# One transformer block on eight cores: own tiles as whole rows, a bias row turned by TensorE, and another order of the last statistics

## Chip, cores and metric

The kernel runs on the eight cores of one Trainium2 chip, each with its own copy of the program and no exchange between them. The metric is the device time of the slowest core in microseconds (us).

## The reference

```python
def _L0_attn_ref(x, Wqkv, bqkv, Wo, bo):
    qkv = jnp.einsum('bsc,cf->bsf', x, Wqkv) + bqkv        # C = 1024, d = 256
    q, k, v = (qkv[:, :, 0], qkv[:, :, 1], qkv[:, :, 2])   # after reshape(B, S, 3, d)
    attn = jax.nn.softmax(jnp.einsum('bqd,bkd->bqk', q, k) * scale, axis=-1)
    out = jnp.einsum('bqk,bkd->bqd', attn, v)
    return jnp.einsum('bqd,dc->bqc', out, Wo) + bo
...
x = L0_attn_x                                              # (1, 2048, 1024) f32
x = x + _layernorm(_L0_attn_ref(_layernorm(x), Wqkv, bqkv, Wo, bo))
x = x + _layernorm(_L0_ffn_ref(_layernorm(x), W_gate, W_up, W_down))   # F = 2752
return x
```

## The kernel before

Each core owns 256 of the 2048 rows (two tiles of 128 rows; the inputs are turned for each core so that its own rows come first). All matrix work keeps f32 accuracy by splitting an operand into a high part in the fp32r type (ScalarE, `L423`, `L562` and others) and a low part, the rest (VectorE or GpSimd, `L284`, `L630`), and by adding three products, high by high, high by low, low by high (`L930` to `L932`).

The stages on TensorE are these. After a warm-up (`L943`), the core's own two tiles are normalised (VectorE `norm_own`, `L694`, into `xn_own`) and transposed (`L936`); q comes from them by wq in three rounds, two with `wq_high` (`L964`) and one with `wq_low` (`L969`), which GpSimd makes (`L387`). Then g = (q) (centred wk), so that the scores of all 2048 rows are a product of g with raw x; the scores run in four blocks of 512 rows, and each block in four pieces of x transposed ("chunks" 0 to 15, two of the eight groups of 128 columns each). Chunks 0 to 3 come from transposes on TensorE, chunks 4 to 15 are loaded through a ring of six buffers: `load_xt(j)` for j from 6 on waits until TensorE has used chunk j - 6. ScalarE makes a chunk's high part (`high_piece`), and its low part is made by GpSimd for the chunks in `POOL_PIECES` and by VectorE for the others (`low_piece`, `L284`). Chunk j lies in buffer j mod 6, so chunk 12 is in buffer 0 and chunk 13 in buffer 1.

Beside this each of the 16 row tiles of x is loaded (`load_rows`), VectorE takes its statistics (`x_stats_of`, `L638` and `L640`), GpSimd makes from them the reciprocal standard deviations (`x_rstd_of`, `L370` to `L373`, four tiles at a time), TensorE spreads those over all partitions (`rstd_row(b)`, `L1027`) and VectorE multiplies the scores with them (`scale_scores`). rstd_row(2) stands after the first six products of block 3 and rstd_row(3) after twelve more. VectorE also makes the low parts of the row tiles (`row_low`, `L650`), which the weighted sum of rows needs. Softmax, the projections, two layer norms and the feed-forward part with its 33 weight items follow.

The order on each engine is written out by hand; an engine runs its list in order and waits at semaphores. All transfers are issued by SyncE, in the order of its list, on one queue. At the start that is: the four halves of the two own tiles (`L317`), two halves of wq, two of wkt, bqkv as 128 rows of 24 bytes (`L322`), row tiles 2 and 3, chunks 4 and 5, row tiles 4 to 9; then chunk 6, row tile 10, chunk 7, row tile 11 and so on to chunk 11 and row tile 15, then chunks 12 to 15.

Of the kernel before, what the change touches and what calls it, by code (L numbers as in the profile page):

```python
# [63 lines left out]
POOL_PIECES = (5, 7, 9, 11, 13)  # L64
# [21 lines left out]
def transformer_block(nc, x, xt, wq, wkt, wv, wo, bqkv, bo, wffn, out):  # L86
# [34 lines left out]
    first_scale = at("first_scale", 201, [BLOCK])  # L121
    probs_t = [at("probs_t0", 96, [2, TILES, P], F32R), at("probs_t1", 144, [2, TILES, P], F32R)]
# [71 lines left out]
    own_loaded = [[sem(f"own_loaded{t}_{h}") for h in range(HALF)] for t in range(QT)]  # L194
    x_loaded = {t: sem(f"x_loaded{t}") for t in range(QT, TILES)}
    wq_loaded = [sem(f"wq_loaded{h}") for h in range(HALF)]
    wkt_loaded = [sem(f"wkt_loaded{d}") for d in range(KD)]
    bqkv_loaded = sem("bqkv_loaded")
# [39 lines left out]
    def cols(i, width=P):  # L238
        return slice(i * width, (i + 1) * width)
# [63 lines left out]
    with nc.Block() as block:  # L303

        @block.sync
        def _(sp):
# [8 lines left out]
            for t in range(QT):  # L315
                for h in range(HALF):
                    sp.dma_start(rows_raw[:, t, cols(h, BANK)], x[cols(t), cols(h, BANK)]).then_inc(own_loaded[t][h], 16)  # L317
            for h in range(HALF):
                sp.dma_start(wq_raw[:, 4 * h:4 * h + 4, :], wq[:, 4 * h:4 * h + 4, :]).then_inc(wq_loaded[h], 16)
            for d in range(KD):  # L320
                sp.dma_start(wkt_raw[:, d, :], wkt[:, d, :]).then_inc(wkt_loaded[d], 16)
            sp.dma_start(bqkv_sb[:], bqkv[:, :, :]).then_inc(bqkv_loaded, 16)  # L322
# [4 lines left out]
            for t in range(4, 10):  # L327
                load_rows(t)
            for j in range(RING, XT):
                load_xt(j)  # L330
                if j - RING < 6:
                    load_rows(10 + j - RING)
# [25 lines left out]
        def _(pool):  # L358
# [36 lines left out]
            low_piece(pool, "pool", 13)  # L395
# [9 lines left out]
        def _(act):  # L405
# [61 lines left out]
            act.wait_ge(bqkv_loaded, 16)  # L467
# [157 lines left out]
        def _(dve):  # L625
# [6 lines left out]
            def x_stats_of(t):  # L632
                if t >= QT:
                    dve.wait_ge(x_loaded[t], 16)
                for h in range(HALF):
                    if t < QT:
                        dve.wait_ge(own_loaded[t][h], 16)
                    dve.bn_stats(x_stats[:, t % (2 * TPB), h, :], rows_raw[:, t, cols(h, BANK)]).then_inc(x_stats_done, 1)  # L638
                dve.wait_ge(x_stats_done, HALF * (t + 1))
                dve.bn_aggr(x_moments[:, :, t], x_stats[:, t % (2 * TPB), :, :]).then_inc(x_moments_done, 1)  # L640
# [76 lines left out]
            dve.wait_ge(bqkv_loaded, 16)  # L717
# [44 lines left out]
            low_piece(dve, "dve", 12)  # L762
            x_stats_of(14)
            x_stats_of(15)
            low_piece(dve, "dve", 14)
# [162 lines left out]
        def _(pe):  # L928
# [29 lines left out]
            for part, ready in ((HIGH, first_high), (LOW, first_low)):  # L958
                pe.wait_ge(ready, 2 * QT)
                for h in range(HALF):  # L960
                    pe.wait_ge(wq_highed, h + 1)
                    for d in range(KD):
                        for k in range(4 * h, 4 * h + 4):
                            pe.matmul(ps[:, 4 + d, 0:OWN], wq_high[:, k, cols(d)], xt_own(part, k), start=part == HIGH and k == 0, stop=False)  # L964
            for h in range(HALF):
                pe.wait_ge(wq_lowed, h + 1)
                for d in range(KD):
                    for k in range(4 * h, 4 * h + 4):
                        last = pe.matmul(ps[:, 4 + d, 0:OWN], wq_low[:, k, cols(d)], xt_own(HIGH, k), start=False, stop=k == KC - 1)  # L969
                    if h == 1:  # L970
                        last.then_inc(q_ready, 1)
# [12 lines left out]

            first_columns(2)
# [313 lines left out]
```

## Time and profile before

| | |
|---|---|
| median of the 2 runs shown | 357.97 us (352.28 and 363.66) |
| profiled execution | 337.7 us |
| its span, slowest core (core 5) | 335.9 us |
| TensorE busy | 320.0 us (95%) |
| VectorE busy | 206.4 us (61%) |
| ScalarE busy | 145.7 us (43%) |
| GpSimd busy | 36.2 us (11%) |
| moved by DMA | 55.81 MB, 166 GB/s over the span |

The profile is of one execution on core 5, the slowest of the eight; the trace also holds the other cores, and a row is of core 5 unless its group says otherwise. Busy time is the union of an engine's instructions, and those of TensorE overlap their successors: products of 128x512 start some 0.23 us apart and are each shown with 0.39. What ended an idle time stands in brackets behind a row.

### The profile page before, as it was taken

What the parts mean: (1) busy time and instruction counts of PE and PEld (TensorE: products, weight loads), DVE (VectorE), ACT (ScalarE), POOL (GpSimd) and SP (SyncE); (2) the same over time, 40 slices, a digit from 0 to 9 for tenths busy, and PEclk for the clock granted to TensorE, in tenths of its full rate; (3) what the DMA queues carried; (4) which work ended last, traced back from release to release, by engine and by line L of the source; (5) the groups of instructions that cost most, each with busy time, mean ns of one, the idle gap of its engine ahead of it and who ended that gap; (6) DMA issues with size and microseconds to landing.
All of it is one profiled execution on the core that took longest, in us unless ns stands there. A gap on an engine that the chain in (4) does not pass through costs nothing.

```text
span 335.9 us, 3779 instructions; the slowest of 8 cores (331.7 to 335.9 us)
## 1 busy us (share of the span) xinstructions
PE 320.0 (95%) x1528; PEld 264.8 (79%) x1528; DVE 206.4 (61%) x257; ACT 145.7 (43%) x162; POOL 36.2 (11%) x46
## 2 busy tenths in 40 slices
PE   6499999999999999999999999999999999999991
PEld 6399888868888878778788887888888988887780
DVE  2839899997989658579604686453561766503002
ACT  1457555745864271472214664451533554401001
POOL 2420444550000001003300000000000000000000
PEclk9669999999999999999999999999999999999998
DMA  7997699701634561950029981934806996200101
GB/s 166 278 311 243 198 276 280 253 2 39 211 102 149 185 191 33 297 235 0 0 55 325 302 321 31 329 140 149 285 5 246 262 296 215 109 0 2 63 0 62
DMA packets 12000, 55.81 MB, mean 166 GB/s; under 512 B 1360, under 2 KB 2384, under 8 KB 7888
## 3 DMA queue, kind: packets, MB, share of 16 engines
q1 hardware_dynamic: 11984, 55.58, 51.6%
q8 instruction: 12, 0.20, 0.3%
q14 instruction: 4, 0.03, 0.0%
HBM read 54.53 MB, written 1.05 MB: 165 GB/s over the span
## 4 chain that ended last, share of the span: by engine, by line
PE 75%; DVE 11%; DMA 7%; ACT 2%; issue 2%; POOL 1%; SPq 0%; POOLq 0%; DVEq 0%
PE ps L930 23%; PE ps L932 22%; PE ps L931 22%; DMA w_raw<-wffn 6%; DVE scalars L638 5%; PE ps L936 3%; PE ps L964 2%; DMA rows_raw<-x 1%; PE ps L1143 1%; DVE xt_low L284 1%; DVE xn_own L694 1%; ACT w_high L562 1%; DVE rows_low L650 1%; DVE scalars L640 1%; POOL scalars L372 1%
## 5 line engine op out<-in xcount | busy, mean ns | idle before, releaser
L630 DVE TENSOR_TENSOR w_low<-w_raw,w_high 128x2048 fp32r<-128x2048 f32 (+1 forms) x33 | 74.1, 2254 | 27.1 <-ACT w_high L562 26.8
L562 ACT CAST w_high<-w_raw 128x2048 fp32r<-128x2048 f32 (+1 forms) x33 | 61.9, 1886 | 48.6 <-DMA w_raw<-wffn 48.5
L930 PE MATMUL ps<-w_high,n_t 128*128 128x512 f32 (+1 forms) x176 | 69.1, 392 | 0.2 <-DVE n_t L630 0.2
L932 PE MATMUL ps<-w_high,n_t 128*128 128x512 f32 (+1 forms) x176 | 67.8, 385 | 0.0
L931 PE MATMUL ps<-w_low,n_t 128*128 128x512 f32 (+1 forms) x176 | 67.7, 385 | 0.0
L930 PEld LDWEIGHTS ps<-w_high,n_t 128*128 128x128 f32 x176 | 33.1, 188 | 6.4 <-DVE n_t L630 0.6
L932 PEld LDWEIGHTS ps<-w_high,n_t 128*128 128x128 f32 x176 | 33.0, 188 | 6.4
L931 PEld LDWEIGHTS ps<-w_low,n_t 128*128 128x128 f32 x176 | 33.1, 188 | 5.9
L930 PE MATMUL ps<-w_high,h_t 128*128 128x512 f32 x88 | 35.2, 400 | 0.0
L931 PE MATMUL ps<-w_low,h_t 128*128 128x512 f32 x88 | 34.3, 390 | 0.0
L932 PE MATMUL ps<-w_high,h_t 128*128 128x512 f32 x88 | 34.3, 389 | 0.0
L377 POOL TENSOR_TENSOR scalars<-scalars 128x1 f32<-128x1 f32 x6 | 5.0, 834 | 249.3 <-DVE scalars L915 166.8
L931 PE MATMUL ps<-rows_low,probs_t 128*128 128x512 f32 x64 | 25.0, 390 | 0.0
L638 DVE BATCH_NORM_STATS2 scalars<-rows_raw 128x6 f32<-128x512 f32 x32 | 20.3, 673 | 5.2 <-DMA rows_raw<-x 5.2
L913 DVE BATCH_NORM_STATS2 scalars<-ps 128x6 f32<-128x512 f32 x4 | 2.7, 694 | 31.0 <-PE ps L932 31.0
L930 PEld LDWEIGHTS ps<-w_high,h_t 128*128 128x128 f32 x88 | 16.5, 187 | 5.7 <-issue 2.5
L621 ACT ACTIVATE x<-z_sb,scalars 128x512 f32<-128x512 f32 x4 | 2.8, 723 | 39.4 <-DVE scalars L923 39.4
L930 PE MATMUL ps<-xt_high,g_t 128*128 128x512 f32 x48 | 19.4, 403 | 0.0
L932 PEld LDWEIGHTS ps<-w_high,h_t 128*128 128x128 f32 x88 | 16.5, 188 | 3.5
L931 PEld LDWEIGHTS ps<-w_low,h_t 128*128 128x128 f32 x88 | 16.5, 188 | 3.1
L932 PE MATMUL ps<-xt_high,g_t 128*128 128x512 f32 x48 | 18.7, 390 | 0.0
L931 PE MATMUL ps<-xt_low,g_t 128*128 128x512 f32 x48 | 18.7, 390 | 0.0
(150 smaller groups left out, 501.8 us busy)
## 6 DMA issues: line engine op xcount, KB each, us to landing
w_raw<-wffn SPq DMA_DIRECT2D x31, 1024.0 KB, 8.3
rows_raw<-x SPq DMA_DIRECT2D x14, 512.0 KB, 13.6
xt_raw<-xt SPq DMA_DIRECT2D x12, 512.0 KB, 7.0
w_raw<-wffn SPq DMA_DIRECT2D x2, 768.0 KB, 6.1
rows_raw<-x SPq DMA_DIRECT2D x4, 256.0 KB, 5.6
wq_raw<-wq SPq DMA_DIRECT2D x2, 512.0 KB, 8.6
wkt_raw<-wkt SPq DMA_DIRECT2D x2, 512.0 KB, 11.6
wv_raw<-wv SPq DMA_DIRECT2D x1, 1024.0 KB, 5.8
```

Of the source, the lines that this page charges most:

```text
L284: engine.tensor_tensor(xt_low[i][:], xt_raw[i][:], xt_high[i][:].bitcast(F32), ALU.subtract).then_inc(xt_lowed[name], 1)
L372: pool.tensor_tensor(x_rstd[:, tiles], x_var_eps[:, tiles], minus_half[:, 0:n], ALU.pow).then_inc(x_rstd_done, n)
L377: pool.tensor_tensor(norm.var_eps[:], norm.moments[:, 1:2], eps[:, 0:1], ALU.add).then_inc(norm.eps_added, 1)
L562: act.copy(w_high[s][:, 0:item_cols(n)], w_raw[s][:, 0:item_cols(n)]).then_inc(w_highed, 1)
L630: return dve.tensor_tensor(dst, src, high.bitcast(F32), ALU.subtract)
L638: dve.bn_stats(x_stats[:, t % (2 * TPB), h, :], rows_raw[:, t, cols(h, BANK)]).then_inc(x_stats_done, 1)
L640: dve.bn_aggr(x_moments[:, :, t], x_stats[:, t % (2 * TPB), :, :]).then_inc(x_moments_done, 1)
L930: pe.matmul(dst, stat(HIGH), mov(HIGH), start=first, stop=False)
L931: pe.matmul(dst, stat(HIGH), mov(LOW), start=False, stop=False)
L932: return pe.matmul(dst, stat(LOW), mov(HIGH), start=False, stop=last)
L936: last = pe.transpose(ps[:, bank, cols(j)], src[:, cols(first + j)], ident[:])
L964: pe.matmul(ps[:, 4 + d, 0:OWN], wq_high[:, k, cols(d)], xt_own(part, k), start=part == HIGH and k == 0, stop=False)
```

## The change

Four parts, all but one of them in the first 75 us.

1. Own tiles: two transfers of whole rows (4 KB per row) in place of four of half rows, each tile with one semaphore; both statistics of a tile wait for the whole tile.
2. bqkv: it is loaded as one row of 768 numbers into one partition, ahead of wkt. TensorE turns it by six transposes of 128x1 between the wq_high and the wq_low products, VectorE copies the six columns out of bank 7 of PSUM, and ScalarE, VectorE and TensorE wait for that copy where they waited for the transfer.
3. Row tiles 10 and 11 are issued with tiles 4 to 9, ahead of chunk 6; tiles 12 to 15 follow chunks 6 to 9.
4. Chunk 13 goes from GpSimd's list to VectorE's, and VectorE takes the statistics of tiles 14 and 15 ahead of the low part of chunk 12.

```diff
-POOL_PIECES = (5, 7, 9, 11, 13)
+POOL_PIECES = (5, 7, 9, 11)
...
+    bqkv_row = at("bqkv_row", 196, [3 * KD * P])
...
             for t in range(QT):
-                for h in range(HALF):
-                    sp.dma_start(rows_raw[:, t, cols(h, BANK)], x[cols(t), cols(h, BANK)]).then_inc(own_loaded[t][h], 16)
+                load_rows(t)
             for h in range(HALF):
                 sp.dma_start(wq_raw[:, 4 * h:4 * h + 4, :], wq[:, 4 * h:4 * h + 4, :]).then_inc(wq_loaded[h], 16)
+            sp.dma_start(bqkv_row[0:1, :], bqkv.rearrange("(o p) i d -> o (p i d)", o=1)).then_inc(bqkv_loaded, 16)
             for d in range(KD):
                 sp.dma_start(wkt_raw[:, d, :], wkt[:, d, :]).then_inc(wkt_loaded[d], 16)
-            sp.dma_start(bqkv_sb[:], bqkv[:, :, :]).then_inc(bqkv_loaded, 16)
...
-            for t in range(4, 10):
+            for t in range(4, 12):
                 load_rows(t)
             for j in range(RING, XT):
                 load_xt(j)
-                if j - RING < 6:
-                    load_rows(10 + j - RING)
+                if j - RING < 4:
+                    load_rows(12 + j - RING)
...
             low_piece(pool, "pool", 11)
-            low_piece(pool, "pool", 13)
             x_rstd_of(12, TPB)
...
-            act.wait_ge(bqkv_loaded, 16)
+            act.wait_ge(bqkv_ready, 1)
...
             def x_stats_of(t):
-                if t >= QT:
-                    dve.wait_ge(x_loaded[t], 16)
+                dve.wait_ge(x_loaded[t], 16)
                 for h in range(HALF):
-                    if t < QT:
-                        dve.wait_ge(own_loaded[t][h], 16)
...
-            dve.wait_ge(bqkv_loaded, 16)
+            dve.wait_ge(bqkv_turned, 1)
+            dve.tensor_copy(bqkv_sb[:], ps[:, 7, 0:3 * KD].rearrange("p (i d) -> p i d", i=3)).then_inc(bqkv_ready, 1)
+            dve.wait_ge(bqkv_ready, 1)
...
             x_stats_of(13)
-            low_piece(dve, "dve", 12)
             x_stats_of(14)
             x_stats_of(15)
+            low_piece(dve, "dve", 12)
+            low_piece(dve, "dve", 13)
             low_piece(dve, "dve", 14)
             low_piece(dve, "dve", 15)
...
+            pe.wait_ge(bqkv_loaded, 16)
+            for i in range(3 * KD):
+                last = pe.transpose(ps[:, 7, i:i + 1], bqkv_row[0:1, i::3 * KD], ident[0:1, 0:1])
+            last.then_inc(bqkv_turned, 1)
...
+            pe.wait_ge(bqkv_ready, 1)
             first_columns(2)
```

The order on VectorE from the statistics of tile 13 to the scaling of block 2's scores (`L659`; names with a number are buffers, `xt_low0` is that of chunk 12, `xt_low1` of chunk 13, `xt_low2` and `xt_low3` of chunks 14 and 15), first before:

```order
L638 BN_STATS scalars_144<-rows_raw_49 128x6 x2
L640 BN_AGGR scalars_144<-scalars_144 128x2
L284 TENSOR_TENSOR xt_low0_59<-xt_raw0_53,xt_high0_65 128x1024
L638 BN_STATS scalars_144<-rows_raw_49 128x6 x2
L640 BN_AGGR scalars_144<-scalars_144 128x2
L638 BN_STATS scalars_144<-rows_raw_49 128x6 x2
L640 BN_AGGR scalars_144<-scalars_144 128x2
L284 TENSOR_TENSOR xt_low2_61<-xt_raw2_55,xt_high2_67 128x1024
L284 TENSOR_TENSOR xt_low3_62<-xt_raw3_56,xt_high3_68 128x1024
L659 ISA probs_82,scalars_144<-ps,rstd_rows_83 128x512
```

And the same place of VectorE's list in the changed kernel:

```order
L633 BN_STATS scalars_145<-rows_raw_49 128x6 x2
L635 BN_AGGR scalars_145<-scalars_145 128x2
L633 BN_STATS scalars_145<-rows_raw_49 128x6 x2
L635 BN_AGGR scalars_145<-scalars_145 128x2
L633 BN_STATS scalars_145<-rows_raw_49 128x6 x2
L635 BN_AGGR scalars_145<-scalars_145 128x2
L284 TENSOR_TENSOR xt_low0_59<-xt_raw0_53,xt_high0_65 128x1024
L284 TENSOR_TENSOR xt_low1_60<-xt_raw1_54,xt_high1_66 128x1024
L284 TENSOR_TENSOR xt_low2_61<-xt_raw2_55,xt_high2_67 128x1024
L284 TENSOR_TENSOR xt_low3_62<-xt_raw3_56,xt_high3_68 128x1024
L654 ISA probs_82,scalars_145<-ps,rstd_rows_83 128x512
```

The low part of chunk 12 moved behind two more statistics, and the low part of chunk 13 is new in this list.

The head of SyncE's list (transfers by what they write), as the difference between the two kernels:

```order
-L317 DMA rows_raw_49<-x 128x512 x4
-L319 DMA wq_raw_72<-wq 128x1024 x2
+L308 DMA rows_raw_49<-x 128x1024 x2
+L318 DMA wq_raw_72<-wq 128x1024 x2
+L319 DMA bqkv_row_88<-bqkv 1x768
 L321 DMA wkt_raw_75<-wkt 128x1024 x2
-L322 DMA scalars_144<-bqkv 128x6
 L308 DMA rows_raw_49<-x 128x1024 x2
 L313 DMA xt_raw4_57<-xt 128x1024
 L313 DMA xt_raw5_58<-xt 128x1024
-L308 DMA rows_raw_49<-x 128x1024 x6
+L308 DMA rows_raw_49<-x 128x1024 x8
```

wq stands two transfers earlier, bqkv moved ahead of wkt and became one row, and two row tiles more stand ahead of the ring.

## Rows read from the trace of the kernel before

**Rows 1.** Page, part 1: busy us (share of the span) and instructions of each engine
```profile
PE 320.0 (95%) x1528; PEld 264.8 (79%) x1528; DVE 206.4 (61%) x257; ACT 145.7 (43%) x162; POOL 36.2 (11%) x46
```
**Rows 2.** Spans of the cores, cores 4 and 5: us and mean granted clock
```profile
core 4: 333.4 us, clock 0.984
core 5: 335.9 us, clock 0.980
```
**Rows 3.** Timeline of core 5's start: start us, us, engine, line, operation, [idle <-releaser]
```profile
5.87 0.69 DVE L638 BATCH_NORM_STATS2 scalars<-rows_raw 128x6 f32<-128x512 f32 x1 [1.77 <-DMA rows_raw<-x]
...
10.61 1.04 ACT L419 CAST wq_high<-wq_raw 128x1024 fp32r<-128x1024 f32 x1 [0.42 <-DMA wq_raw<-wq]
...
11.33 3.04 DVE L694 TENSOR_SCALAR xn_own<-rows_raw,scalars 128x512 f32<-128x512 f32 x2
11.74 2.35 POOL L387 TENSOR_TENSOR wq_low<-wq_raw,wq_high 128x1024 fp32r<-128x1024 f32 x1 [0.16 <-ACT wq_high L419]
...
25.41 0.39 PE L930 MATMUL ps<-q_t,wkt_high 128*128 128x256 f32 x1
```
**Rows 4.** The same timeline of core 4's start
```profile
10.44 1.05 ACT L419 CAST wq_high<-wq_raw 128x1024 fp32r<-128x1024 f32 x1 [1.06 <-DMA wq_raw<-wq]
...
10.52 0.99 DVE L694 TENSOR_SCALAR xn_own<-rows_raw,scalars 128x512 f32<-128x512 f32 x2
...
11.57 4.75 POOL L387 TENSOR_TENSOR wq_low<-wq_raw,wq_high 128x1024 fp32r<-128x1024 f32 x2 [0.80 <-ACT wq_high L419]
...
22.23 0.38 PE L930 MATMUL ps<-q_t,wkt_high 128*128 128x256 f32 x1
```
**Rows 5.** Waits of TensorE on core 2: us in total, times, longest us
```profile
PE ps L930 <- POOL xt_low L284: 2.1, 2, 1.1
```
**Rows 6.** Busy us by stretch, core 5: engines (x), granted clock, DMA share, GB/s
```profile
12.00:22.00 10.00, 7.94 (x35) 7.14 (x36) 6.54 (x8) 5.36 (x7) 4.47 (x2) 0.50 0.97 280
```
**Rows 7.** Timeline of SyncE on core 5: issues of transfers
```profile
0.72 1.80 SPq L317 DMA_DIRECT2D rows_raw<-x  x4
2.57 0.90 SPq L319 DMA_DIRECT2D wq_raw<-wq  x2
```
**Rows 8.** Line 322, the transfer of bqkv, core 5
```profile
L322 SPq DMA_DIRECT2D scalars<-bqkv x1: 607/607/607, 5.8 to 5.8; - x1
...
DMA to landing us min/median/max: 12.0/12.0/12.0
```
**Rows 9.** From q to g, core 5: two pieces of the chain, then the timeline
```profile
16.22 6.61 PE ps L964 x32
...
24.75 0.87 PE ps L936 x8
...
19.45 1.28 DVE L720 SCALAR_TENSOR_TENSOR wkt_low<-wkt_raw,wkt_neg_mean,wkt_high 128x1024 fp32r<-128x1024 f32 x1 [0.90 <-ACT wkt_high L440]
24.37 0.89 ACT L445 ACTIVATE q_t<-ps,scalars 128x256 fp32r<-128x256 f32 x2 [3.99 <-PE ps L969]
```
**Rows 10.** Timeline of VectorE around chunk 12, core 5
```profile
65.31 1.17 DVE L284 TENSOR_TENSOR xt_low<-xt_raw,xt_high 128x1024 fp32r<-128x1024 f32 x1
66.40 1.28 DVE L638 BATCH_NORM_STATS2 scalars<-rows_raw 128x6 f32<-128x512 f32 x2
...
67.84 1.24 DVE L638 BATCH_NORM_STATS2 scalars<-rows_raw 128x6 f32<-128x512 f32 x2
```
**Rows 11.** Timeline of TensorE: first products with chunks 12 and 13, last rstd_row
```profile
66.83 0.39 PE L930 MATMUL ps<-xt_high,g_t 128*128 128x512 f32 x1
...
68.80 0.50 PE L930 MATMUL ps<-xt_high,g_t 128*128 128x512 f32 x1
...
72.47 0.65 PE L1027 MATMUL ps<-ident,scalars 128*128 128x128 f32 x4 [0.33 <-POOL scalars L372]
```
**Rows 12.** First weighing on VectorE (timeline) and first transposes of probabilities (chain)
```profile
77.42 1.40 DVE L678 TENSOR_TENSOR probs<-probs,rstd_rows 128x512 f32<-128x512 f32 x2 [0.88 <-ACT probs L507]
...
78.60 0.44 PE ps L936 x4
```
**Rows 13.** Lower halves of row tiles on VectorE: ns min/median/max, first and last start
```profile
L650 DVE SCALAR_TENSOR_TENSOR rows_low<-rows_raw,scalars,rows_high_a x8: 1275/1279/3468, 52.3 to 89.8; 128x1024 fp32r<-128x1024 f32 x8
```

## What I predict

> **What bounds the kernel now.** I read the page first, then the spans of the cores, the waits of TensorE, the start of each core in order of time, and VectorE's and TensorE's rows between 59 and 79 us. TensorE is busy 320.0 of 335.9 us on the slowest core [rows 1]: its work sets the time, and what can change is when the steady stream starts and where it is interrupted. The cores do the same work but do not end together: core 4 after 333.4 us, core 5, the last, after 335.9 [rows 2]. The reader is to see how that difference arises. The first product of the stage that makes g starts at 25.41 us on core 5 [rows 3] and at 22.23 on core 4 [rows 4]. From there to the end it is 335.9 - 25.41 = 310.5 us on core 5 and 333.4 - 22.23 = 311.2 on core 4. So the slowest core is the one that starts late, plus the few waits on the way: 0.33 us at the transposes that spread the last reciprocal deviations (rstd_row(3)) on core 5 [rows 11], and 2.1 us in two waits for chunks of x that GpSimd splits on core 2 [rows 5].
>
> Why core 5 starts late is in [rows 3]. The second half of own tile 0 was seen only at 5.87 us, after VectorE had sat idle for 1.77. And the two halves of xn_own for tile 1 took 3.04 us in place of the 0.99 they take on core 4 [rows 4], because GpSimd began wq_low at 11.74, while the second half was still to come. TensorE waited, its granted clock fell to 0.50 between 12 and 22 us [rows 6] (the lower of the levels 1.2 and 2.4 GHz), and the stage was 3.2 us behind core 4. The Trainium skill, page "SBUF — State Buffer", section "Who interferes with whom", says that a GpSimd instruction and a VectorE instruction that need the shared pair of ports exclude one another for a whole instruction, by order of issue. By that rule the second half had to wait until GpSimd's end at 14.09; the trace agrees, since the pair ended at 14.37.
>
> **The change part by part.** The sum is made on core 5.
>
> *Own tiles as whole rows.* Two transfers replace four; each of the four costs SyncE 1.80/4 = 0.45 us of issue, so wq is issued some 0.9 us earlier than at 2.57 [rows 7]. Tile 0's two statistics (0.64 us each, a step between starts) now run one behind the other after the whole tile is there. No row shows a whole tile landing alone, so bounds from [rows 3]: the first half's statistic of 0.69 had ended when the idle time of 1.77 before 5.87 began, so that half was there at 3.40. If the whole tile is, both statistics have ended at 3.40 + 1.33 = 4.73 in place of 5.87 + 0.69 = 6.56: -1.8 us. If it lands at 5.87, as the second half did, the first statistic no longer hides: +0.6. The bytes are the same and I take the middle, a landing at 4.64: **-0.6 us**.
>
> *The meeting of xn_own and wq_low.* On core 5 wq's first half was split from 10.61, 0.72 us ahead of xn_own at 11.33, and they met. On core 4 it was 0.08 ahead (10.44, 10.52); wq_low began at 11.57, when the second half had started, and they did not [rows 3, 4]. An earlier wq makes the lead longer, an earlier tile 1 makes it longer too or shorter by as much. With 0.9 us more, core 4 would have a lead of about 1.0 and meet as well. The transfers share one queue, so all of the 0.9 need not arrive, but of eight cores only one must meet to set the time. I take it that the slowest core still has the meeting: **0**. If none has it, core 5 gains 25.41 - 22.23 = 3.2 us less its late half, and a core like 4 becomes the slowest.
>
> *bqkv as a row.* The small transfer took 12.0 us to land [rows 8], from 5.8 to 17.8 us, and its readers came later: wkt_low(0) at 19.45 and ScalarE's q at 24.37 [rows 9]. Landing sooner is worth 0. What comes in is six transposes on TensorE between the products with wq_high and those with wq_low, where it runs without a gap. Eight transposes in one run stand in the chain with 0.87 us [rows 9], so 0.11 each: six cost **+0.65 us**. Above, the four of rstd_row took 0.65 with the first one's start [rows 11], 0.16 each, which gives 1.0; a shorter one no row shows. The end of this stage (ScalarE's q, VectorE's low part, the transposes of tile 2, g) hangs on the last of the wq_low products, so all of it is on the path. The page "TensorE: Matmul & The Clock Gate" of the Trainium skill, section "Part 4: PE-mode transpose", gives about 275 ns for one transpose in a kernel; by it six would be 1.65 us and the sum 1.0 larger. The trace does not agree for transposes in a run: eight took 0.87 us.
>
> VectorE gets a wait for these transposes ahead of a short copy of six columns, and behind it stand wkt_low(0) and the low part of q. TensorE ends the wq_high products at 16.22 + 6.61 = 22.8 us [rows 9]; with 0.65 and the copy, wkt_low(0) would run from about 23.7 to 24.9 instead of from 19.45, while ScalarE's q(0), itself 0.65 later, ends at about 25.5. Hidden with half a microsecond; if the cover is gone, what is over is paid one to one. TensorE's own wait for the copy, ahead of the transposes of tile 2, is met well before.
>
> *Two more row tiles ahead of the waiting chunks.* Tiles 10 and 11 go out with tiles 4 to 9, ahead of the first chunk that waits for its place in the ring, tiles 12 to 15 move up two places, and chunks 10 and 11 have none behind them. On core 5 no statistic waited for its rows: **0** there, and two transfers more in the first queue delay only what nobody yet waits for. On the cores where chunks came late (core 2's 2.1 us) it is what can end those waits, but they are not the slowest.
>
> *Last statistics ahead of the last lower halves; chunk 13 from GpSimd to VectorE.* Before, VectorE split chunk 12 from 65.31 to 66.4 and then took the statistics of tiles 14 and 15, which start at 66.40 and 67.84, 1.44 us apart [rows 10]. TensorE's first product with chunk 12 starts at 66.83 [rows 11], so there was 0.4 us to spare. Now both tiles' statistics come first: chunk 12 is ready 2 x 1.44 = 2.88 us later, at 69.3. VectorE has no gap on core 5 into which this could go, so TensorE waits 69.3 - 66.83 = **+2.45 us** at chunk 12. Chunk 13 follows 1.09 later, at 70.4; TensorE needs it after six products and the transposes of rstd_row(2), 1.97 us after chunk 12 [rows 11], at 71.3, so it is covered by 0.9. In exchange the statistics of tile 15 end 1.1 us earlier, GpSimd is free of chunk 13, and the 0.33 us wait at 72.47 [rows 11] goes: **-0.33**. VectorE's softmax then starts later too, by the one split that it took over (1.1 us), but TensorE is 2.1 later, and the margin of about 0.5 us between the end of the first weighing (77.42 + 0.7) and the transposes that use it (78.60) [rows 12] grows.
>
> Sum on core 5: -0.6 + 0 + 0.65 + 0 + 2.45 - 0.33 = **+2.2 us**. The profiled execution took 337.7 us, 1.8 over its span; it becomes 339.9. The two runs shown took 352.28 and 363.66, 14.6 and 26 us over the profiled one, which no row explains. I carry the change to the lower, nearer one: 352.28 + 2.2 = **354.5 us**.
>
> **The rivals.**
> - *Nobody meets at the start, the wait at chunk 12 comes.* Then a core like 4 is the slowest: 333.4 + 0.65 + 2.45 - 0.33 + 1.8 = 338.0 (its wait at rstd_row put at core 5's), no change to the profiled 337.7; 352.6 on the runs. For it: core 4, and a meeting takes a lead of wq that only core 5 had. Against: the earlier wq.
> - *VectorE is early enough, no wait at chunk 12.* It must reach tile 13 by 2.45 us sooner. VectorE's lower halves of row tiles take 1.28 us, but the longest took 3.47 [rows 13], the one that met GpSimd at chunk 11 (row tile 1): one such meeting fewer gives 2.2. But the order around it (statistics of tile 11, GpSimd's three scalars, its chunk 11) isn't touched, and it would recur. Then 337.7 - 0.6 + 0.65 - 0.33 = 337.4, and 335.5 with a clean start as well. This one is faster than before.
> - *The wait at chunk 12 also costs the clock.* Core 5's waits at the start were followed by ten microseconds at a granted 0.50 [rows 6]; if 2.45 us of idle at 67 us did the same, up to half of ten is added: 339.9 + 5 = 344.9, 359.5 on the runs, 2.1% slower than 337.7. It decides if TensorE's clock reads 0.50 behind the wait. Against: on core 5 TensorE has no listed wait between 25 and 72 us, unlike at the start.
>
> **How the numbers follow.** Forecast 0.44, clean start 0.28, no wait at chunk 12 0.20, clock 0.08. The forecast's own range on the profiled level, from the ends of the terms, is -1.8 + 0.65 + 2.45 - 0.33 = +1.0 to 0.6 + 1.0 + 2.45 - 0.33 = +3.7, 338.7 to 341.4. The range of the time must also hold both levels of execution that are shown: down to 335.5 on the profiled one, rounded to 335, and up to 363.66 + 2.2 = 366. All cases but the clock's lie within 2% of the time before (about what a measurement of this kernel can tell from no change); the two runs shown are themselves 3.2% apart, so a median may read over 2% off on either side: faster 0.11, same 0.78, slower 0.11.
>
> **What would show it.** Right: six short transposes of bqkv ahead of the wq_low products; TensorE waiting 1 to 2.5 us for chunk 12's lower half on VectorE; no wait at the last rstd_row; no waits for GpSimd's chunks on any core; xn_own of tile 1 at about 3 us on at least one core. Wrong: chunk 12 in time, or xn_own at 1.0 us on all cores with g starting before 23 us; a low clock after 67 us; a wait at the first transposes of the probabilities.

## The result, and the profile after

The changed kernel is slower: its time is **1.013 times** that of before, 95% interval 1.0085 to 1.0175, on medians of 341.0 us and, for the kernel before on the same chip, 336.7. (Of ten timed executions of the kernel before, five took 336.2 to 338.6 us, and five, the two shown ahead of the prediction among them, 351.7 to 363.7; only the first five are compared, since in a long one whose cores are on record, of 351.6 us, two cores show a granted clock of 0.91 and the others 0.98 or more.) The profiled execution of the changed kernel took 340.49 us, its slowest core 338.2. The page's first part and the spans of six of its cores, answering to [rows 1, 2]:

```profile
PE 320.5 (95%) x1534; PEld 266.3 (79%) x1534; DVE 207.6 (61%) x259; ACT 145.8 (43%) x162; POOL 33.3 (10%) x45
...
core 0: 332.6 us, clock 0.991
core 1: 337.5 us, clock 0.985
core 2: 338.2 us, clock 0.985
core 3: 335.4 us, clock 0.989
core 4: 333.0 us, clock 0.990
core 5: 337.5 us, clock 0.977
```

TensorE does the same work (320.5 us for 320.0). The cores no longer end near one another with one late exception: cores 1, 2, 5 and 6 end after 337.5 to 338.2 us, the other four after 332.6 to 336.0. The start of core 2, answering to [rows 3] (start us, us, engine, line, operation, idle before and releaser):

```profile
5.71 1.28 DVE L633 BATCH_NORM_STATS2 scalars<-rows_raw 128x6 f32<-128x512 f32 x2 [5.71 <-DMA rows_raw<-x]
...
11.77 3.02 DVE L689 TENSOR_SCALAR xn_own<-rows_raw,scalars 128x512 f32<-128x512 f32 x2
...
10.63 1.04 ACT L417 CAST wq_high<-wq_raw 128x1024 fp32r<-128x1024 f32 x1
...
11.99 2.52 POOL L386 TENSOR_TENSOR wq_low<-wq_raw,wq_high 128x1024 fp32r<-128x1024 f32 x1
...
14.85 1.12 PE L934 MATMUL ps<-ident,xn_own 128*128 128x128 f32 x4 [1.83 <-DVE xn_own L689]
16.64 6.04 PE L962 MATMUL ps<-xt_first,wq_high 128*128 128x256 f32 x32 [0.68 <-ACT xt_first L413]
22.61 0.96 PE L965 MATMUL ps<-ident,bqkv_row 1*128 1x1 f32 x6
23.50 2.17 PE L971 MATMUL ps<-xt_first,wq_low 128*128 128x256 f32 x16
...
26.34 0.38 PE L928 MATMUL ps<-q_t,wkt_high 128*128 128x256 f32 x1
```

and of core 0, answering to [rows 4]:

```profile
4.11 1.29 DVE L633 BATCH_NORM_STATS2 scalars<-rows_raw 128x6 f32<-128x512 f32 x2 [4.11 <-DMA rows_raw<-x]
...
10.17 1.00 DVE L689 TENSOR_SCALAR xn_own<-rows_raw,scalars 128x512 f32<-128x512 f32 x2
...
11.62 4.72 POOL L386 TENSOR_TENSOR wq_low<-wq_raw,wq_high 128x1024 fp32r<-128x1024 f32 x2 [1.20 <-ACT wq_high L417]
...
21.68 0.38 PE L928 MATMUL ps<-q_t,wkt_high 128*128 128x256 f32 x1
```

The whole first tile is there at 4.11 us on core 0 and at 5.71 on core 2. wq's first half is split from 10.5 to 10.6 us on both. So on core 0 xn_own of the second tile (10.17) is done before wq_low begins, and on core 2 it (11.77) runs into wq_low (11.99): the second half must wait for the end of GpSimd (POOL in the rows) at 14.51, and the pair takes 3.02 us. The first product for g starts at 26.34 in place of 21.68. All four late cores read so (xn_own 3.02 to 3.03 us), none of the others does (0.99 to 1.00).

The second new wait is the predicted one, at chunk 12. VectorE and TensorE of core 2, answering to [rows 10, 11]:

```profile
66.27 1.23 DVE L633 BATCH_NORM_STATS2 scalars<-rows_raw 128x6 f32<-128x512 f32 x2
...
67.66 1.23 DVE L633 BATCH_NORM_STATS2 scalars<-rows_raw 128x6 f32<-128x512 f32 x2
...
69.05 3.44 DVE L284 TENSOR_TENSOR xt_low<-xt_raw,xt_high 128x1024 fp32r<-128x1024 f32 x3
...
70.28 0.50 PE L928 MATMUL ps<-xt_high,g_t 128*128 128x512 f32 x1 [2.35 <-DVE xt_low L284]
...
75.00 0.60 PE L1030 MATMUL ps<-ident,scalars 128*128 128x128 f32 x4
```

TensorE waits there for 1.80 to 2.35 us on every core; the wait at the last rstd_row is gone (75.00, no bracket), and so are the waits for the chunks that POOL splits [rows 5].

### The profile page after: what moved, and what is told of

The parts are those of the page before. It is cut to its first block, busy times and chain, and to the rows that moved or that the text cites. A ratio compares the mean times of both kernels' runs of the same rounds, so it can differ in the third digit from the quotient of the medians.

```text
span 338.2 us, 3791 instructions; the slowest of 8 cores (332.6 to 338.2 us)
## 1 busy us (share of the span) xinstructions
PE 320.5 (95%) x1534; PEld 266.3 (79%) x1534; DVE 207.6 (61%) x259; ACT 145.8 (43%) x162; POOL 33.3 (10%) x45
## 4 chain that ended last, share of the span: by engine, by line
PE 75%; DVE 12%; DMA 7%; ACT 2%; issue 2%; POOL 0%; DVEq 0%; POOLq 0%; SPq 0%
PE ps L928 23%; PE ps L930 22%; PE ps L929 22%; DMA w_raw<-wffn 5%; DVE scalars L633 5%; PE ps L934 3%; PE ps L962 2%; DMA rows_raw<-x 1%; PE ps L1146 1%; DVE xt_low L284 1%; DVE xn_own L689 1%; ACT w_high L560 1%; DVE rows_low L645 1%; DVE scalars L635 1%; PE ps L971 1%
## 5 line engine op out<-in xcount | busy, mean ns | idle before, releaser
L574 ACT CAST h_t<-ps 128x512 fp32r<-128x512 f32 x10 | 5.8, 583 | 30.3 <-PE ps L1146 30.3
```

The lines of the kernel that those rows point to most:

```text
L574: act.copy(h_t[c][:, HIGH, :, cols(q)], spread(2 + gi % 2, 4)).then_inc(ht_high, 1)
```

## The experiments

Ratios are to the kernel before on the same chip, from five rounds each, with 95% intervals. "The meeting" is xn_own of the second own tile running into wq_low, as on core 2 above; a "late core" is one that has its first own tile late. "g" is the start of the product for g, and "the way to the probabilities" is the time from there to the first transposes of the probabilities.

**One part undone at a time.** Undoing the order of the statistics:

```diff
-POOL_PIECES = (5, 7, 9, 11)
+POOL_PIECES = (5, 7, 9, 11, 13)
             x_stats_of(13)
+            low_piece(dve, "dve", 12)
             x_stats_of(14)
             x_stats_of(15)
-            low_piece(dve, "dve", 12)
-            low_piece(dve, "dve", 13)
```

> The changed kernel with its fourth part undone: chunk 13 back on POOL, chunk 12's lower half ahead of the statistics of tiles 14 and 15. Theory (the wait at chunk 12 is added time): the 1.8 to 2.35 us that TensorE waits at chunk 12 on every core of the changed kernel are gone, a wait of some 0.3 for the last row of 1/std comes back, and the time falls by 1.5 to 2.0 us, to about 338.7 where the changed kernel's profile has 340.5. Rival (the wait is only moved: TensorE would wait for the softmax or for POOL's chunk 13 instead): the time stays within 0.5 us of the changed kernel's.

Measured 1.0134 (1.0108 to 1.016). The wait at chunk 12 is gone, but on all eight cores two others stand in its place, at chunk 14 and at the last rstd_row; core 1:

```profile
72.72 0.50 PE L928 MATMUL ps<-xt_high,g_t 128*128 128x512 f32 x1 [0.43 <-DVE xt_low L284]
...
74.72 0.65 PE L1030 MATMUL ps<-ident,scalars 128*128 128x128 f32 x4 [0.37 <-POOL scalars L371]
```

The way to the probabilities is 53.5 us on every core, from 53.98 to 56.16 in the changed kernel; on late cores that is only 0.5 to 1.1 us less. Four cores still had the meeting, g starting there at 26.3 to 27.2 us (25.9 to 26.8 in the changed kernel), and the time is that of the changed kernel. The wait is real, and in part it only moved, as the rival says.

Own tiles as halves again:

```diff
-                load_rows(t)
+                for h in range(HALF):
+                    sp.dma_start(rows_raw[:, t, cols(h, BANK)], x[cols(t), cols(h, BANK)]).then_inc(own_loaded[t][h], 16)
```

> The changed kernel with its first part undone: the two own tiles come as four half tiles again. Theory (whole tiles land late on half of the cores, and a late tile makes xn_own meet wq_low): the first statistic starts by 4.5 to 5 us, xn_own of the second tile takes 1.0 us on at least 6 of 8 cores (on 4 in the changed kernel), the product for g starts at 21 to 23 us there, and the time falls by 2 to 3.5 us. Rival (the meetings come from the earlier wq, whose issue moved up because two loads fewer stand ahead of it): wq is issued later again, but so is the statistic, and the cores with a meeting are as many as before the edit; the time falls by less than 1 us.

Measured 1.010 (1.0062 to 1.0138), 0.3% below the changed kernel and not the 2 to 3.5 us expected. The first half is there at 3.3 to 4.2 us; two cores of eight have the meeting, on both because wq was split early (9.3 to 9.4 us), not because the tile was late. So most of the loss is still there with the first part undone.

bqkv as before, loaded behind wkt, with the row, the transposes and the copy taken out:

```diff
-            sp.dma_start(bqkv_row[0:1, :], bqkv.rearrange("(o p) i d -> o (p i d)", o=1)).then_inc(bqkv_loaded, 16)
...
+            sp.dma_start(bqkv_sb[:], bqkv[:, :, :]).then_inc(bqkv_loaded, 16)
...
-            for i in range(3 * KD):
-                last = pe.transpose(ps[:, 7, i:i + 1], bqkv_row[0:1, i::3 * KD], ident[0:1, 0:1])
```

> The changed kernel with its second part undone: bqkv comes in as 128 short rows again, behind wkt, and TensorE turns nothing. Theory (the six transposes of 0.15 us are added time on every core): the product for g starts 0.9 us earlier against the end of the wq_high products, and the time falls by 0.9 us. Rival (the transposes fill a gap in which TensorE would wait for wq_low or for the upper half of q): it falls by less than 0.3 us.

Measured 1.0172 (1.0143 to 1.0201). No gain showed: four cores had the meeting, g started there at 25.1 to 26.2 us (25.9 to 26.8 in the changed kernel), and the wait at chunk 12 was 1.8 to 2.8 us. What the start gained, some 0.5 us in the mean of the late cores, was lost behind that wait: on three of the four late cores the granted clock fell to 0.50 there, and the way to the probabilities took 55.8 to 56.1 us.

Row tiles 10 and 11 behind the waiting chunks again:

```diff
-            for t in range(4, 12):
+            for t in range(4, 10):
-                if j - RING < 4:
-                    load_rows(12 + j - RING)
+                if j - RING < 6:
+                    load_rows(10 + j - RING)
```

> The changed kernel with its third part undone: row tiles 10 and 11 stand behind the waiting chunks again. Theory (the early tiles are what keeps POOL's chunks and DVE's statistics in time, and is worth something on the cores with waits for POOL): waits of TensorE for POOL's chunks of 0.4 to 2 us come back on some cores, the wait at chunk 12 stays at 1.8 to 2.4, and the time is 0 to 1.5 us longer. Rival (the early tiles bring DVE's row_low and POOL's chunks together, so that DVE is late at chunk 12): the wait at chunk 12 shrinks by 1 us or more and the time falls.

Measured 1.0164 (1.0134 to 1.0194). The wait at chunk 12 stayed at 1.8 to 2.7 us, as the theory had it, but the waits for POOL's chunks did not come back; what kept chunks 9 and 11 in time is open. Here too the clock fell behind the wait at chunk 12 on three of the four late cores. Core 1, the slowest (busy us by stretch of PE, PEld, DVE, ACT and POOL, then the granted clock, DMA share and GB/s):

```profile
70.62 0.50 PE L928 MATMUL ps<-xt_high,g_t 128*128 128x512 f32 x1 [2.71 <-DVE xt_low L284]
...
72.00:74.00 2.00, 2.00 (x9) 1.62 (x8) 1.97 (x2) 0.70 (x2) 0.89 (x2) 0.50 0.00 0
```

Undoing one part helped in no case by more than 0.3%: four cores kept the meeting in three of the four runs and two in the fourth, three runs kept the wait at chunk 12, and the slowest core sets the time. So the parts were put on the kernel before instead.

**The first part alone**, on the kernel before:

```diff
-                for h in range(HALF):
-                    sp.dma_start(rows_raw[:, t, cols(h, BANK)], x[cols(t), cols(h, BANK)]).then_inc(own_loaded[t][h], 16)
+                load_rows(t)
```

> The kernel before with the first part of the change alone: the two own tiles as two whole tiles of 512 KB. Theory (two neighbouring cores share their loads, so a whole tile reaches one of each pair early and the other 1.5 us later; the late one normalizes its second tile while POOL makes the first wq_low, and both slow down): the first statistic starts at 4.0 to 4.4 us on four cores and at 5.5 to 6.1 us on the other four, one late core in each pair (0 and 1, 2 and 3, 4 and 5, 6 and 7); on the late ones xn_own of the second tile takes 3.0 us and g starts at 25 to 26 us; the time is 2.5 to 4 us (0.8 to 1.2%) above the kernel before. Rival (the loss needs the other parts: the transposes, or the wait at chunk 12): within 1 us of the kernel before.

Measured 1.0122 (1.0099 to 1.0146), 4.1 us of 336: alone it costs nearly as much as the whole change. Cores 2 and 3, the two of one pair:

```profile
4.02 1.29 DVE L633 BATCH_NORM_STATS2 scalars<-rows_raw 128x6 f32<-128x512 f32 x2 [4.02 <-DMA rows_raw<-x]
...
10.08 1.00 DVE L689 TENSOR_SCALAR xn_own<-rows_raw,scalars 128x512 f32<-128x512 f32 x2
...
5.90 1.29 DVE L633 BATCH_NORM_STATS2 scalars<-rows_raw 128x6 f32<-128x512 f32 x2 [5.90 <-DMA rows_raw<-x]
...
11.96 3.02 DVE L689 TENSOR_SCALAR xn_own<-rows_raw,scalars 128x512 f32<-128x512 f32 x2
...
12.18 2.52 POOL L385 TENSOR_TENSOR wq_low<-wq_raw,wq_high 128x1024 fp32r<-128x1024 f32 x1
```

The upper two rows are core 2's, the lower three core 3's. In this and the other six profiles with two whole own tiles exactly one core of each pair (0 and 1, 2 and 3, 4 and 5, 6 and 7) is the late one, which of the two changes from run to run: 28 pairs of 28, the first statistic at 3.95 to 4.54 us on one and at 5.40 to 6.12 on the other. In the timed executions the two spans of a pair differ by 5.0 us in the median with this part alone, and by 1.7 in the kernel before beside it.

A mixed form, on the changed kernel: the first tile as two halves, the second whole.

```diff
-            for t in range(QT):
-                load_rows(t)
+            for h in range(HALF):
+                sp.dma_start(rows_raw[:, 0, cols(h, BANK)], x[cols(0), cols(h, BANK)]).then_inc(first_loaded[h], 16)
+            load_rows(1)
```

> The changed kernel with its first own tile in two halves of 256 KB, the second still whole. Theory (what matters is when the first tile is there on the later core of a pair): the first statistic starts at 3.3 to 4.2 us on every core, at most 2 of 8 cores have xn_own at 3 us, g starts at 21 to 23.5 us elsewhere, and the time falls 2 to 3 us below the changed kernel's, where all halves gave about 1 to 2. Rival (the second whole tile is late in its turn): three or more cores still have the meeting, and the time stays within 1 us of the changed kernel's.

Measured 1.0138 (1.0113 to 1.0164), the rival's side. The first half was there by 4.2 us on all cores, but on cores 1, 3 and 7 the second was seen only at 5.9 to 6.0, and those three had the meeting. That the neighbour's whole tile holds the half back is argued, not shown: on core 5 of the kernel before a second half came at 5.87 us with halves on every core.

**The meeting barred**, first on the changed kernel, then on the kernel before:

```diff
+            pool.wait_ge(own_normed, HALF * QT)
             for h in range(HALF):
                 half = slice(4 * h, 4 * h + 4)
                 pool.wait_ge(wq_highed, h + 1)
```

> The changed kernel, with one wait more: POOL starts the first wq_low only when DVE has written all four halves of xn_own. Theory (DVE's tensor_scalar and POOL's tensor_tensor hold each other up while they run together): xn_own of the second tile takes 1.0 us on all eight cores, the products with wq_high start at 14.3 to 15.0 us on the late cores instead of 16.4 to 16.9, g starts there at 23.5 to 24.5 us instead of 26 to 27, and the time falls by 1.5 to 2.5 us. Rival (the 3 us are late data or a late wait, not POOL): xn_own stays at 3 us on the late cores, and the time is that of the changed kernel or longer.

Measured 1.0134 (1.010 to 1.0168). Core 2, late again (its tile was there at 6.00 us):

```profile
12.06 0.99 DVE L690 TENSOR_SCALAR xn_own<-rows_raw,scalars 128x512 f32<-128x512 f32 x2
...
13.14 4.71 POOL L387 TENSOR_TENSOR wq_low<-wq_raw,wq_high 128x1024 fp32r<-128x1024 f32 x2 [0.83 <-DVE xn_own L690]
...
14.48 5.36 PE L963 MATMUL ps<-xt_first,wq_high 128*128 128x256 f32 x32 [0.70 <-ACT xt_first L414]
```

The start came out as the theory has it: xn_own at 0.99 to 1.00 us on all eight cores, the products 2.2 us earlier than on core 2 of the changed kernel, g at 23.3 to 24.8 us on the late cores. The ratio is not lower. In the profile the slowest core is now core 1 (337.4 us), which started early (g at 21.95) and lost it at chunk 12, and the late core with the last start (core 0, g at 24.79) ends 0.2 us before it. Core 1:

```profile
65.77 0.50 PE L929 MATMUL ps<-xt_high,g_t 128*128 128x512 f32 x1 [2.23 <-DVE xt_low L284]
...
66.00:68.00 2.00, 2.00 (x11) 1.68 (x10) 2.00 (x3) 0.00 (x0) 2.00 (x2) 0.82 0.03 8
68.00:70.00 2.00, 2.00 (x7) 1.61 (x6) 2.00 (x4) 1.63 (x2) 0.03 (x1) 0.50 0.00 0
70.00:72.00 2.00, 2.00 (x8) 1.55 (x8) 2.00 (x4) 0.00 (x0) 0.00 (x0) 0.83 0.00 0
```

Behind the wait the clock fell to 0.50, and the way to the probabilities took 56.05 us, with 53.5 to 54.1 on the four late cores. Cores 3 and 6 of this run and cores 3 and 7 of the changed kernel did the same.

> The kernel before with that wait alone. Theory: where a core has the meeting (one core of eight in the profile of before, the one with the longest span by 1.4 us) it is gone, no core starts g later than 23.5 us, and the time falls by 0.5 to 2 us. Rival (the other cores now wait for wq_low, which starts later): g starts later on the cores without a meeting, and the time is the same or longer.

Measured 0.9969 (0.995 to 0.9988): a small gain. No xn_own took over 1.0 us, and g started at 19.5 to 22.7 us.

**A base without the meetings, and the other parts on it.** The kernel before with POOL's wait and with row_low(0) to row_low(3) later on VectorE:

```diff
             x_stats_of(10)
-            row_low(0)
             x_stats_of(11)
...
             x_stats_of(12)
-            row_low(1)
...
-            row_low(2)
-            row_low(3)
+            row_low(0)
+            row_low(1)
             scale_scores(3, 0)
...
             weigh(0, 1)
+            row_low(2)
...
             softmax_shift(1)
+            row_low(3)
```

> The kernel before with POOL's wait for xn_own and, beside it, the first four lower halves of the row tiles moved on DVE: row_low(0) and row_low(1) go from among the statistics to behind the scores of block 2, and row_low(2) and row_low(3) one place later each. Theory (row_low and POOL's chunks 9, 11 and 13 hold each other up, and row_low makes DVE late at chunks 10 and 12; the waits of 0.3 to 1.9 us that TensorE has between 60 and 70 us come from that): these waits are gone or under 0.5 us on all cores, from the product for g to the first transposes of the probabilities it takes 52 to 52.5 us on every core (51.9 to 55.6 with POOL's wait alone), and the time falls by 2 to 3 us, to about 332. Rival (DVE is full and the work only comes later): waits for the lower parts of the probabilities or for the row tiles of the same size come after 72 us, and the time is that of POOL's wait alone.

Measured 0.9983 (0.9958 to 1.0008), 334.8 us and not the 332 expected. VectorE's waits went, and four cores came to 51.9 to 52.2 us on the way to the probabilities, but the other four still waited 0.7 to 1.1 us for POOL's chunk 13. A new wait of 0.20 to 0.35 for row_low stands at 84 to 88 us.

On this base one part of the change at a time, as its diff has it; first the early row tiles (`range(4, 12)`):

> The same, and with the third part of the change: row tiles 10 and 11 ahead of the waiting chunks. Theory (the chunks are not late for their loads once row_low is out of the way): within 0.5 us of the kernel without the third part. Rival (the two early tiles put xt's chunks 6 and 7 behind 1 MB, 2.5 us at 400 GB/s): a wait for an upper half or a chunk of up to 2.5 us appears between 40 and 60 us.

Measured 0.9943 (0.9921 to 0.9965), 0.4% or 1.3 us below the run without, with intervals that just overlap: here the third part is worth something. The wait for chunk 13 is gone, and seven of eight cores take 51.9 us to the probabilities.

Then the order of the last statistics, with chunk 13 on VectorE:

> The same as the first of these, and with the fourth part of the change: chunk 13 on DVE, the statistics of tiles 14 and 15 ahead of chunk 12. Theory (the wait at chunk 12 is made by that order, and is added time): TensorE waits at chunk 12 for 1 to 2.4 us on every core, the way from g to the first transposes is 53 to 54.5 us, and the time is 1 to 2 us above the kernel without it. Rival (the way behind the scores is shorter by as much, since the statistics are done sooner): the time is within 0.5 us.

Measured 0.9993 (0.9968 to 1.0018), 0.1% above the base, within the intervals. With row_low out of the way the wait at chunk 12 was 0.6 to 1.7 us on five cores, under 0.2 on the others, and it stands in the place of the base's waits for chunk 13 on four cores. No run puts this part alone on the kernel before with row_low where it was, so the price of the whole wait of 2 us there is open.

And bqkv as a row:

> The same as the first of these, and with the second part of the change: bqkv as one row, turned by six transposes of TensorE. Theory (the transposes are added time where the start has no other wait): g starts 0.9 us later against the end of the products with wq_high on every core, and the time is 0.9 us above the kernel without it. Rival (TensorE would have waited there anyway): within 0.3 us.

Measured 1.0036 (1.0012 to 1.0061), 0.53% or 1.8 us above the base. Core 0:

```profile
19.29 0.96 PE L971 MATMUL ps<-ident,bqkv_row 1*128 1x1 f32 x6
20.18 2.17 PE L977 MATMUL ps<-xt_first,wq_low 128*128 128x256 f32 x16
```

0.89 us from the first transpose to the products behind. g starts at 22.6 us in the mean over the cores, 21.2 in the base; of the 1.4 us the transposes are 0.9, and 0.3 is that the products with wq_high start later in this profile (13.2 for 12.9 us in the mean).

**What was left open then:** how the late cores' loss divides. The first part on the best base so far (the early row tiles included), with the meeting barred:

> The kernel before with POOL's wait, the later row_low and the early row tiles (0.994 of the kernel before), and with the first part of the change put on it: whole own tiles. The meeting on DVE and POOL is barred here, so this prices the late tile by itself. Theory (on one core of each pair the tile is 1.5 us late, and what follows is a chain): the first statistic starts at 5.5 to 6.1 us on four cores, xn_own takes 1.0 us everywhere, g starts there at 22.5 to 24 us (19.6 to 22.7 without the part), and the time is 1 to 2 us above the kernel without the part, where the part alone on the kernel before cost about 4. Rival (the late tile costs nothing without the meeting, since wq lands at 9.7 us or later anyway): within 0.5 us.

Measured 1.000 (0.9976 to 1.0023), 0.57% or 1.9 us above the run without it. g started at 21.9 to 23.8 us on the four late cores, mean 22.9, and at 20.9 in the mean on the others: 2.0 us for the late tile alone. With the meeting (first part alone) the means were 25.4 and 21.2: 4.1. So of what a late core loses at the start about half is the late tile and half is the meeting.

The clock, on the same base:

```diff
+FILL = (20, 6)
                     transposes(first_bank(i, g), xn_own[:, i, :], 4 * g, 4).then_inc(first_ready, 1)
+                for n in range(FILL[i]):
+                    pe.transpose(ps[:, 7, cols(n % 4)], ident[:], ident[:])
```

> The kernel before with POOL's wait, the later row_low and the early row tiles, and TensorE kept busy in its two waits at the start: 20 transposes of the identity into a free bank behind those of the first own tile, 6 behind those of the second. Theory (the granted clock falls to 0.50 for the products with wq_high because TensorE idles 2.4 to 2.8 us between the own tiles' transposes): the clock stays at 1.00 from 12 to 18 us on all cores, the 32 products take 4.1 us (4.1 to 6.5 without the filling), g starts at 19.3 to 20.8 us, and the time falls by 1.5 to 2 us, to about 0.989 of the kernel before. Rival (the wait for the lower half of wq takes the place, or the clock falls all the same): g starts no earlier than without it.

Measured 0.9932 (0.9905 to 0.996). Core 5:

```profile
8.22 2.35 PE L951 MATMUL ps<-ident 128*128 128x128 f32 x20
10.78 1.11 PE L938 MATMUL ps<-ident,xn_own 128*128 128x128 f32 x8 [0.20 <-DVE xn_own L696]
11.73 0.82 PE L951 MATMUL ps<-ident 128*128 128x128 f32 x6
13.27 4.10 PE L968 MATMUL ps<-xt_first,wq_high 128*128 128x256 f32 x32 [0.73 <-ACT xt_first L417]
...
20.41 1.09 PE L938 MATMUL ps<-ident,rows_raw 128*128 128x128 f32 x8 [1.12 <-DMA rows_raw<-x]
```

The 32 products take 4.08 to 4.10 us on all cores (4.1 to 6.5 without the filling), so what lowered the clock there was TensorE's idle time before them. Part of that is taken back: here TensorE waits 1.12 us for row tile 2, on core 0 0.55 for q's lower half, and g starts at 19.6 to 21.3 us instead of 19.6 to 22.7 (means 20.4 and 21.5). The time cannot be told from the run without the filling, and misses the 0.989 expected. This is the fastest version tried: 0.7% under the kernel before, some 2% under the changed one.

## Why the prediction was wrong

**The step that failed is the own tiles' -0.6, with the zero for the meeting that hangs on it.** For want of a row I took the middle of two landings, 4.64 us, for every core. No core lies there: a whole tile is there at 3.95 to 4.54 us on one core of a pair and at 5.40 to 6.12 on the other. The second is near my late bound, 5.87 and +0.6, which came from a half that was itself late: on core 2 xn_own of the second tile starts at 11.77 us, on core 5 of the kernel before at 11.33, so +0.44 where I had -0.6. The pairs could be seen ahead: in the trace of before the first half is there at 3.3 to 3.5 us on one core of each pair and at 4.0 to 4.4 on the other. I had also looked for the meeting's cause in the wrong place, an earlier wq. In the changed kernel wq is issued 0.9 us sooner (at 1.64 us on core 2, for 2.57) but split when it was before, at 10.3 to 11.1 us, and it is the tile that comes late; an early wq made two cores meet only with the halves back. The part costs 4.1 us alone, 1.9 with the meeting barred.

It is not the whole loss: without it the other three parts still make 1.010. The prices of the parts do not add up (1.2% for the first alone, 1.0% for the others, 1.3% for all); the slowest core sets the time, and how the parts share in it is open.

**The base hid this.** I set the meeting to 0 because the slowest core of the profile had it already, and "of eight cores only one must meet to set the time". That holds for the one execution that was profiled: 337.7 us, 1.0 above the median of 336.7 on the chip of the result, with a slowest core of 335.9. In the timed executions of the kernel before beside the experiments, the slowest core takes 333.5 to 334.1 us in the median of each set, and 2 of 80 reach 335.9: by their spans, most of them have no such core. My rival of a clean start was the usual state of before, and not that of after. The two profiles alone would not show it, since each has a meeting on its slowest core.

**The level.** 354.5 us rests on 352.28, 14.6 us over the profiled execution, for which I had no row; measured were 341.0. On the profile's own level I had 339.9, and the profiled execution after took 340.49. That these are near is partly luck, since the terms were off both ways: from core 5 of before to core 2 of after, g starts 0.93 us later (25.41 to 26.34) where I had +0.05, and the way to the probabilities is 1.55 us longer (53.03 to 54.58) where I had +2.12. In the medians the change costs 4.3 us, twice my +2.2.

Point by point, the other steps:

- *The transposes of bqkv*: the mechanism was right (in the chain, on every core), the size too small: +0.65 forecast from 128-column transposes at 0.11 each, 0.89 measured, 0.15 each, inside the upper bound of 1.0. On a base without the meeting the part costs 0.53%. VectorE's wait for them was hidden, as forecast: on core 2 the low part of q still waits for ScalarE's q.
- *The wait at chunk 12*: forecast 2.45, measured 1.80 to 2.35 on all eight cores, and the 0.33 at rstd_row went. Its price in the time came out as less: undoing the order in the changed kernel brought nothing that can be measured, but there waits of 0.43 and 0.35 us came in its place and g started later on the late cores; added to the clean base it cost 0.1%, where VectorE reached chunk 12 sooner and POOL's waits for chunk 13 went.
- *The clock behind that wait*, a rival at 0.08: it came, on cores 3 and 7, with about 1.5 us more on the way to the probabilities (56.05 against 54.58 on core 2 with the same wait), not 5. So one of my signs of being wrong, a low clock after 67 us, is there on core 7. In the changed kernel's profile these were early cores and not the slowest; with halves, bqkv or the row tiles undone the slowest core of the profile was one that had both the meeting and this. In the six profiles with the new order and row_low where it was it came on 19 of 48 cores, after waits of 1.80 to 2.76 us, and the length of the wait does not decide: cores with waits of up to 2.55 us kept the clock.
- *Two more row tiles*: 0 forecast for the slowest core. Undone in the changed kernel it made no difference beyond the interval; on the clean base it gains 0.4%.

Where the expectations of my experiments missed the time (the order, the halves or bqkv undone, POOL's wait in the changed kernel), they mostly erred in one way: I priced each wait as if its core were the slowest with and without it, and as if nothing else came in its place.

## What to carry to other kernels

With the same program on all cores, a loss is priced on the slowest core of each execution: look at all cores' spans in several executions before taking one profile's slowest core as the base, since a chance event of one core there becomes, after a change, the rule on four. Fewer and larger first transfers need not start the work sooner: here the first half was there by 4.2 us on every core and the whole tile only by 6.1, so what the first instruction waits for had better come in small pieces when neighbouring cores load at once. And to price one part of a change, bar the loss that hides it first, then add the part.

## What the runs showed of the hardware

Neighbouring cores do not get their first loads evenly. Busy us by stretch, clock, DMA share and GB/s, in the changed kernel, first core 0, then core 1:

```profile
2.00:3.00 1.00, 1.00 (x6) 1.00 (x6) 0.00 (x0) 0.00 (x1) 0.00 (x0) 1.00 0.67 246
3.00:4.00 1.00, 1.00 (x7) 1.00 (x6) 0.00 (x0) 0.00 (x0) 0.00 (x0) 1.00 1.09 442
...
2.00:3.00 1.00, 1.00 (x6) 1.00 (x6) 0.00 (x0) 0.00 (x1) 0.00 (x0) 1.00 0.84 164
3.00:4.00 1.00, 1.00 (x7) 1.00 (x6) 0.00 (x0) 0.00 (x0) 0.00 (x0) 1.00 0.91 283
```

From 3 to 4 us core 0 gets 442 GB/s and core 1 283, together 725; each core's time counts from its own first instruction, so that this is the same microsecond on both is assumed. The Trainium skill, page "HBM Reference", section "Specifications (TRN2)", says that the two cores of a pair share about 716 GB/s, some 358 each when both stream. The sum is near that; even halves are not seen, over so short a stretch. What picks the core that goes first is not shown, but one thing goes with it: in all 28 pairs the late core is the one whose records begin 12 to 13 us ahead of its first instruction, while its neighbour's begin 24 us to 8.5 ms ahead.

VectorE's tensor_scalar and POOL's tensor_tensor excluded one another here for whole instructions: 3.02 us for the two halves of xn_own with POOL's start between them, 0.99 once POOL was made to wait. The Trainium skill, page "SBUF — State Buffer", section "Who interferes with whom", states that rule for instructions that need the port pair which the two engines share, and these runs agree with it.

A transpose of a single row of 128 columns was no cheaper than one of 128 rows: 0.15 us each in a run of six (0.89 us to the products behind), for 0.12 (20 transposes of the identity in 2.35 us), both at a granted clock of 1.00.

A wait of TensorE for other engines can cost more than its length: behind waits of 1.80 to 2.76 us at chunk 12 the granted clock fell to 0.50 on 19 of 48 cores, for some 1.5 us more.
